# Scores and maxima of three attentions on row halves of TensorE, with a compact query operand and rows of maxima added by VectorE

## The chip, the cores and the metric

The kernel runs on the 8 NeuronCores of one Trainium2 chip. Every core does the same work on another half of a batch's queries, without talking to the others. The metric is the device time of the slowest core, in microseconds (us). PE is TensorE, DVE VectorE, ACT ScalarE, POOL GpSimd, SP SyncE.

## What is computed

x has 4 batches of 256 tokens by 128, ctx 4 batches of 512 tokens by 128. There are 16 heads of 8 dimensions everywhere.

```python
x = x + cross_attention0(layernorm(x), ctx, mask=key padding)    # queries and keys normed per head
x = x + ffn0(layernorm(x))      # self-attention over 256 tokens, norm, 8 experts top 2 (256 wide, relu), norm
x = x + cross_attention1(layernorm(x), ctx, ctx, mask=full query x key mask)
x = x + ffn1(layernorm(x))      # 8 experts top 1 (512 wide, gelu)

# each attention: p = softmax(q @ k.T * scale, masked); out = (p @ v) @ Wo + bo
```

## The kernel before

A core has 128 own queries. The first attention ("cross0", i = 0) is done for all 256 tokens of the batch against 512 keys, since the self-attention behind it needs them; the self-attention (i = 1) for 128 queries against 256 keys; the third ("cross1", i = 2) for 128 queries against 512 keys. Between them stand norms and the experts. Every engine has its own instruction stream, written out by hand, and waits on semaphores.

**Operands.** Scores are bf16 products. Queries and keys are split into three bf16 parts, and selection matrices place the parts of a head on 64 rows; a pair of heads, even and odd, makes 128. `Kop[i]` has one slot a pair, and `Qop[i]` one slot a head, in which the 64 rows of the other head are zero (GpSimd writes the zeros ahead, L344 `blank_q`). So a product over 128 rows gives one head. Row 0 of a half carries the mask of the keys (row `ROW_MASK`), row 32 (`ROW_MAX`) carries the row's maximum on the query side and -1 on the key side, so that the product gives score minus maximum. `build` (L963) issues the selection products, DVE and ACT copy them from PSUM (`build_keys` L458 and L680, `build_queries` L468 and L692; a unit's queries in two half-height copies).

**Units.** 16 heads are four units of four (`HU` = 4). For each unit: `max_step` (L1006) forms scores with queries on the partitions, DVE reduces them to maxima (L715, or L708 with the mask in cross1, then a copy L712); `max_rows` (L991) turns the maxima into rows of PSUM with one-column products; ACT copies the rows into the operand (`max_row` L478, two copies a unit). Then `score_bank` (L1030) forms the scores with keys on the partitions, in cross1 after a product of the mask (L1041); ACT takes the exponential (`exps`, L497); `value_tile` (L1050) multiplies by the values, four heads on four column strips of 32; ACT copies the result (`evacuate`, L503); `to_tokens` (L1065) turns it; DVE divides by the sum (`normalise`, L719).

**Order.** `attention(i)` on PE (L1131) begins with a hand-written start (L1076 to L1129) in which building and maxima alternate, and then goes through steps g: the score banks of a key tile, the maxima steps that are due (`made`, with `AHEAD`), the value products of an earlier step (`lag` 1 or 2). Maxima go through banks 0 to 3, scores through 4, 5 and for some 3 and 7, values through 6, rows through 7. In the last unit the earlier units are turned to tokens between the steps. ACT evacuates unit u-1 after the exponentials of step `lag`-1 of unit u. PE keeps its clock with filler products (`keep_warm` L910).

Of the kernel before, what the change touches and what calls it, by code (L numbers as in the profile page):

```python
# [13 lines left out]
P = 128  # L14
# [27 lines left out]
AHEAD = (2, 3, 2)  # L42
# [17 lines left out]
class Phase:  # L60


    def __init__(self, i, name, nq, nk, sem, shared, mask, exp_scale, build_banks):
# [4 lines left out]
        self.max_width, self.max_turns = (1, 3) if mask == "full" else (2, 2)  # L68
        self.max_steps = HU * self.qt * self.keys // (BANK * self.max_width)
        self.tile_banks = HU * nq // BANK  # L70
        self.score_banks = nk * self.tile_banks
        self.score_places = (4, 5, 3) if mask == "full" else (4, 5)
        self.lag = 3 - self.tile_banks
# [19 lines left out]
        self.max_done = s("max_done")  # L93
        self.max_col = s("max_col")
        self.row_ps = s("row_ps")
        self.row_ready = s("row_ready")
# [53 lines left out]
def build(nc, I, out):  # L150
    ctx = ExitStack()
    with ctx:
# [7 lines left out]
             Phase(1, "self", OWN, SQ // P, sem, heads, None, ISQ, (4, 5, 6, 7, 4, 5, 6, 0)),  # L160
# [4 lines left out]
        Qop = [sb(f"Qop{i}", [P, H, a.nq], BF16) for i, a in enumerate(A)]  # L165
# [28 lines left out]
        mst = sb("mst", [P, UNITS, 8], BF16)  # L194
# [44 lines left out]
        qblank = sem("qblank")  # L239
# [27 lines left out]
        halves = lambda u, j: slice(u * HU + j, (u + 1) * HU, 2)  # L267

# [11 lines left out]
        def score_bank_of(a, u, s):  # L280

            return (4, 5, 3, 7)[s % 4] if u == UNITS - 1 else a.score_places[(u * a.score_banks + s) % len(a.score_places)]

        def scores_before(a, n):

            places = [score_bank_of(a, *divmod(m, a.score_banks)) for m in range(n + 1)]
            return max((m + 1 for m in range(n) if places[m] == places[n]), default=0)

        def act_halves(a, u):

            return 2 if a.mask and (a.mask, u) not in (("key", 0), ("key", 2), ("key", 3), ("full", 0)) else 1

        def rows_step(a, u):

            return a.nk - 1 if u == 0 or a.nk == 2 else a.nk - 2
# [41 lines left out]
        def _(pool):  # L337
# [6 lines left out]
            def blank_q(i):  # L344

                G.memset(Qop[i][:].bitcast(F32), 0.0).then_inc(qblank, 1)

# [26 lines left out]
            blank_q(0)  # L374
# [8 lines left out]
            blank_q(1)  # L383
            blank_q(2)
# [22 lines left out]
        def _(act):  # L407
# [60 lines left out]
            def build_queries(i, u):  # L468

                a = A[i]  # L470
                act.wait_ge(qblank, a.turn)
                act.wait_ge(a.select_ps[1], u + 1)
                for j in range(act_halves(a, u)):
                    rows = slice(HALF * j, HALF * (j + 1))
                    S.activation(Qop[i][rows, halves(u, j), :], build_bank(a, u, a.key_banks)[rows], ACT.Identity,  # L475
                                 bias=special[1][rows, :]).then_inc(a.act_op[1], 1)

            def max_row(i, u, j):  # L478

                a = A[i]  # L480
                act.wait_ge(a.row_ps, u + 1)
                row = slice(HALF * j + ROW_MAX, HALF * j + ROW_MAX + 1)
                S.copy(Qop[i][row, halves(u, j), :], PS[row, 7, 0:2 * a.nq].rearrange("p (h q) -> p h q", h=2)).then_inc(a.row_ready, 1)  # L483

            def exps(i, u, k):

                a = A[i]
                if k == 0:
# [5 lines left out]
                for s in range(k * a.tile_banks, (k + 1) * a.tile_banks):  # L494
                    n = u * a.score_banks + s
                    act.wait_ge(a.score_ps, n + 1)
# [852 lines left out]
```

## Time and profile before

| | us |
|---|---|
| median of 3 runs (lowest, highest) | 157.47 (156.82, 158.44) |
| span of the profiled execution, slowest core (core 4) | 155.6 |
| spans of the other cores | 148.1 to 154.7 |
| busy on the slowest core: PE, DVE, ACT, POOL | 136.3, 86.8, 85.7, 41.0 |

The profile has the span, from the first to the last instruction of the core; no total of that one execution is given beside it, and the median of the runs is 1.9 us above it. Matmuls overlap, and their ends are modelled, so a line's busy time is not the sum of its means. PEld is the load of weights. "Idle before" is how long the engine had nothing, and behind the arrow stands what ended it.

### The profile page before, as it was taken

Reading aid. Unit: us, or ns where it says so; the run is one execution under the profiler, and the core shown is the slowest. Engines: PE = TensorE matmul, PEld = TensorE weight load, DVE = VectorE, ACT = ScalarE, POOL = GpSimd, SP = SyncE. Lnnn points to the kernel's source line nnn. Section 1 sums busy time; section 2 is a strip of 40 time slices with the busy share of each in tenths; the row PEclk is TensorE's granted clock in tenths of the full one; section 3 lists DMA queues with packets and bytes.
Section 4 is the critical chain, followed back from the end, with each engine's and each line's share of the span. In section 5 each row is a group of like instructions: output and inputs, shape, how many; then the busy total and the mean of one; then the engine's idle time right before and its main releaser. Section 6 shows DMA issues by size and latency. Waiting matters only on the chain.

```text
span 155.6 us, 2967 instructions; the slowest of 8 cores (148.1 to 155.6 us)
## 1 busy us (share of the span) xinstructions
PE 136.3 (88%) x1124; PEld 81.6 (52%) x1134; DVE 86.8 (56%) x219; ACT 85.7 (55%) x200; POOL 41.0 (26%) x66
## 2 busy tenths in 40 slices
PE   7916989999999998978868899997879999999993
PEld 2506934453343334446644439962434555469993
DVE  4598279899987212326972337572868702342132
ACT  3231295568878996114679305602297786139850
POOL 8999105999995000010000010011000000010000
PEclk9999999999999999999999999999999999999999
DMA  4599910000002799970000000000000000000000
GB/s 126 112 229 261 322 58 2 4 2 2 0 14 91 130 137 354 390 277 0 4 0 0 4 0 0 0 4 0 2 0 0 4 2 4 0 0 0 4 0 17
DMA packets 7414, 9.95 MB, mean 64 GB/s; under 512 B 480, under 2 KB 4840, under 8 KB 7400
## 3 DMA queue, kind: packets, MB, share of 16 engines
q1 hardware_dynamic: 7400, 9.76, 22.8%
q8 instruction: 9, 0.15, 0.4%
q14 instruction: 5, 0.04, 0.1%
HBM read 9.30 MB, written 0.46 MB: 63 GB/s over the span
## 4 chain that ended last, share of the span: by engine, by line
PE 47%; issue 23%; DVE 14%; ACT 10%; DMA 2%; POOL 2%; POOLq 0%; DVEq 0%; ACTq 0%
PE PS L1194 7%; PE PS L1203 6%; PE PS L977 5%; PE PS L1059 5%; DVE XN L629 5%; ACT prob L497 5%; PE PS L1046 4%; PE PS L1022 4%; PE PS L914 3%; ACT Qop L483 2%; DMA pack_fold<-in_fold 2%; DVE mst L715 2%; POOL rs L342 2%; PE PS L929 1%; DVE Qop L698 1%
## 5 line engine op out<-in xcount | busy, mean ns | idle before, releaser
L497 ACT ACTIVATE prob<-PS 128x512 f32<-128x512 f32 x56 | 31.6, 596 | 7.1 <-PE PS L1046 6.2
L715 DVE TENSOR_REDUCE mst<-PS 128x2 bf16<-128x1024 f32 (+1 forms) x20 | 23.6, 1219 | 3.1 <-PE PS L1022 3.0
L342 POOL TENSOR_TENSOR rs<-veps,minus_half 128x1 f32<-128x1 f32 (+1 forms) x5 | 2.9, 579 | 84.9 <-DVE veps L624 84.9
L914 PE MATMUL PS<-warm 128*128 128x512 bf16 x85 | 23.8, 401 | 1.5 <-POOL warm L362 0.9
L1059 PE MATMUL PS<-prob,Vop 128*32 128x128 f32 (+1 forms) x320 | 20.0, 326 | 1.7 <-ACT osb L503 0.8
L1046 PE MATMUL PS<-Qop,Kop 128*128 128x128 bf16 (+1 forms) x160 | 20.0, 242 | 1.6 <-ACT prob L497 0.5
L1046 PEld LDWEIGHTS PS<-Qop,Kop 128*128 128x128 bf16 x160 | 11.7, 98 | 11.6 <-ACT prob L497 5.1
L1022 PE MATMUL PS<-Kop,Qop 128*128 128x512 bf16 (+1 forms) x61 | 16.2, 352 | 1.1 <-DVE Qop L698 0.6
L725 DVE RECIPROCAL rden<-PS 128x4 f32<-128x4 f32 (+1 forms) x12 | 2.3, 190 | 22.4 <-PE PS L1070 22.4
L914 PEld LDWEIGHTS PS<-warm 128*128 128x128 bf16 x91 | 9.2, 106 | 8.0 <-issue 2.2
L544 ACT ACTIVATE hid<-PS,w1s 128x128 f32<-128x128 f32 x48 | 12.9, 378 | 0.4 <-PE PS L1194 0.4
L1203 PE MATMUL PS<-w2s,hid 128*128 128x128 f32 x96 | 12.6, 277 | 0.0
L1194 PE MATMUL PS<-xT,w1s 128*128 128x128 f32 x96 | 12.5, 277 | 0.0
L475 ACT ACTIVATE Qop<-PS,special_q 64x256 bf16<-64x256 f32 (+1 forms) x16 | 8.6, 535 | 6.8 <-PE PS L977 6.5
L708 DVE CUSTOM_DVE_ANT_0 junk<-PS,mask_qk 128x512 bf16<-128x512 f32 x16 | 10.5, 688 | 3.2 <-PE PS L1022 3.2
L1059 PEld LDWEIGHTS PS<-prob,Vop 128*32 128x32 f32 x320 | 6.6, 108 | 10.3 <-issue 5.6
L1203 PEld LDWEIGHTS PS<-w2s,hid 128*128 128x128 f32 x96 | 11.5, 192 | 0.3
L1194 PEld LDWEIGHTS PS<-xT,w1s 128*128 128x128 f32 x96 | 11.5, 192 | 0.0
L483 ACT CAST Qop<-PS 1x256 bf16<-1x256 f32 (+1 forms) x24 | 10.4, 435 | 1.8 <-PE PS L1002 1.2
L412 ACT COPY xT<-PS 128x256 f32<-128x256 f32 (+1 forms) x4 | 1.3, 319 | 17.5 <-PE PS L898 17.5
L389 POOL TENSOR_SCALAR Kop<-Kop,special_k 128x4096 bf16<-128x4096 bf16 x1 | 10.6, 10635 | 0.1
L806 DVE SCALAR_TENSOR_TENSOR XB<-PS,gweight,XB 128x128 f32<-128x128 f32 x14 | 4.9, 351 | 8.2 <-PE PS L1203 7.7
(173 smaller groups left out, 200.0 us busy)
## 6 DMA issues: line engine op xcount, KB each, us to landing
w1s<-in_w SPq DMA_DIRECT2D x1, 2064.0 KB, 11.5
w2s<-in_w SPq DMA_DIRECT2D x1, 2048.0 KB, 16.3
w1s<-in_w SPq DMA_DIRECT2D x1, 1032.0 KB, 9.7
w2s<-in_w SPq DMA_DIRECT2D x1, 1024.0 KB, 12.2
pack_middle_rows<-in_middle_rows SPq DMA_DIRECT2D x1, 520.0 KB, 9.0
pack_middle<-in_middle SPq DMA_DIRECT2D x1, 449.5 KB, 7.1
kept_k<-kparts SPq DMA_DIRECT2D x1, 384.0 KB, 3.4
Kop<-kept_k SPq DMA_DIRECT2D x2, 192.0 KB
```

The source lines that it names most:

```text
L389: G.tensor_scalar(Kop[2][:], Kop[2][:], special[0][:], None, ALU.add).then_inc(k2_blank, 1)
L483: S.copy(Qop[i][row, halves(u, j), :], PS[row, 7, 0:2 * a.nq].rearrange("p (h q) -> p h q", h=2)).then_inc(a.row_ready, 1)
L497: S.activation(prob[:, u % 2, s * BANK:(s + 1) * BANK], PS[:, score_bank_of(a, u, s), :], ACT.Exp, scale=a.exp_scale).then_inc(a.exp_done, 1)
L544: S.activation(hid[:, e % HIDDEN, f, :], PS[:, e % 4, f * P:(f + 1) * P], m.act, bias=w1s[i][:, e, m.ft * P + f:m.ft * P + f + 1]).then_in ...
L708: V.tensor_tensor_reduce(out=junk[:, at, :], in0=PS[:, at, :], in1=mask_qk[:], scale=1.0, scalar=LOWEST, op0=ALU.add, op1=ALU.max, accum_o ...
L715: V.tensor_reduce(mst[:, u, per * b:per * (b + 1)], PS[:, at:at + a.max_width, :].rearrange("p b (h k) -> p (b h) k", k=a.keys), AX.X, ALU ...
L914: mm(PS[:, bank, :], repeated(P), repeated(BANK), start=True, stop=True)
L1022: last = mm(PS[:, n % a.max_turns * a.max_width + bank, at:at + a.keys], Qop[i][:, u * HU + h, q * P:(q + 1) * P], Kop[i][:, (u * HU + h) ...
L1046: last = mm(PS[:, bank, c * a.nq:(c + 1) * a.nq], Kop[i][:, (u * HU + h) // 2, kt * P:(kt + 1) * P], Qop[i][:, u * HU + h, :], start=a.mas ...
L1059: last = mm(PS[32 * h:32 * h + 32, 6, 0:a.nq], Vop[i][:, kt, u * HU + h, :], prob[:, u % 2, (kt * HU + h) * a.nq:(kt * HU + h + 1) * a.nq] ...
L1194: last = mm(PS[:, e % 4, f * P:(f + 1) * P], w1s[i][:, e, f * P:(f + 1) * P], xT[:, 0:P], start=True, stop=True)
L1203: last = mm(PS[:, 4 + e % DOWNS, 0:D], hid[:, e % HIDDEN, f, :], w2s[i][:, e, f * D:(f + 1) * D], start=f == 0, stop=f == m.ft - 1)
```

## The change

`Qop[i]` gets one slot a pair, both heads on their own 64 rows, nothing zero. Scores and maxima are products over the 64 rows of the head, the even head's and the odd head's one after the other into different banks. Maxima go through "turns" of two banks, 0 and 1 or 2 and 3; the rows of maxima take a turn of their own. They are formed in all 128 partitions by a product with a 128-column operand `mst` whose other columns are zero (`mst` is blanked by GpSimd), and VectorE adds them to the query operand. The order of the turns is in `TURNS`. A step has now two score banks everywhere (even heads, odd heads) in banks 4, 5 and 7, so cross0 has 16 steps, the self-attention 4, cross1 8. All units are turned to tokens after the last step. ACT evacuates unit u-1 after step 1 of unit u (step 0 in the self-attention). Query copies are one instruction a unit, on DVE for unit 0 of cross0 and units 1 and 3 of the self-attention, else on ACT.

```diff
-AHEAD = (2, 3, 2)
+AHEAD = (6, 3, 4)
...
-        Qop = [sb(f"Qop{i}", [P, H, a.nq], BF16) for i, a in enumerate(A)]
+        Qop = [sb(f"Qop{i}", [P, PAIRS, a.nq], BF16) for i, a in enumerate(A)]
...
+        def rows_after(i, u):
+            return A[i].max_steps if i == 0 and u == 0 or u == UNITS - 1 else A[i].max_steps + 1
+        def turns(i):
+            a, order = A[i], []
+            for u in range(UNITS):
+                for b in range(a.max_steps):
+                    order.append(("max", u, b))
+                    for v in range(u + 1):
+                        if ("rows", v, 0) not in order and (u - v) * a.max_steps + b + 1 >= rows_after(i, v):
+                            order.append(("rows", v, 0))
+            return order
...
 # ACT
-                        if u and k == a.lag - 1:
+                        if u and t == min(1, a.steps - 1):
                             evacuate(i, u - 1)
-                S.copy(Qop[i][row, halves(u, j), :], PS[row, 7, 0:2 * a.nq].rearrange("p (h q) -> p h q", h=2)).then_inc(a.row_ready, 1)
...
 # DVE
+            def max_rows(i, n, u):
+                dve.wait_ge(a.row_ps, u + 1)
+                q = Qop[i][:, u * HU // 2:(u + 1) * HU // 2, :]
+                V.tensor_tensor(q, PS[:, n % 2 * 2, 0:2 * a.nq].rearrange("p (a q) -> p a q", a=2), q, ALU.add).then_inc(a.turn_done, 1)
+            OPERANDS_AFTER = ((0, 1, 2, 3), (0, 0, 1, 1), (0, 1, 2, 3))
+                for n, (what, u, b) in enumerate(TURNS[i]):
+                    if what == "max":
+                        maxima(i, n, u, b)
+                    else:
+                        max_rows(i, n, u)
+                    for v in range(1, UNITS):
+                        if n == OPERANDS_AFTER[i][v]:
+                            build_keys(i, v)
+                            build_queries(i, v)
...
 # PE
+            def turn_step(i, n):
+                what, u, b = TURNS[i][n]
+                at = n % 2 * 2
+                if n >= 2:
+                    pe.wait_ge(a.turn_done, n - 1)
...
+                if what == "rows":
+                    pe.wait_ge(a.turn_done, max(m for m in range(n) if TURNS[i][m][:2] == ("max", u)) + 1)
+                    for p in range(HU // 2):
+                        for q in range(a.qt):
+                            last = mm(PS[:, at, p * a.nq + q * P:p * a.nq + (q + 1) * P], mst[:, u, p * a.qt + q, :], identb[:],
+                                      start=True, stop=True)
...
+                    for j in range(2):
+                        last = mm(PS[:, at + j, c * a.keys:(c + 1) * a.keys], Qop[i][head_rows(j), pair, q * P:(q + 1) * P],
+                                  Kop[i][head_rows(j), pair, :], start=True, stop=True)
+            def score_step(i, u, t):
+                first = 2 * (u * a.steps + t)
+                pe.wait_ge(a.turn_done, TURNS[i].index(("rows", u, 0)) + 1)
+                for s in (first, first + 1):
+                    if s >= 3:
+                        pe.wait_ge(a.exp_done, s - 2)
...
+            def value_step(i, u, t):
+                pe.wait_ge(a.exp_done, 2 * (u * a.steps + t + 1))
+                if t == 0 and u:
+                    pe.wait_ge(a.o_ready, a.u0 + u)
...
             def start_cross0():
                 build_keys(0, 0)
                 build_queries(0, 0)
+                turn_step(0, 0)
                 build_keys(0, 1)
-                max_step(0, 0)
+                turn_step(0, 1)
                 build_queries(0, 1)
+                build(0, 2, 0)
                 pe.wait_ge(A[0].v_ready, A[0].nk)
+                turn_step(0, 2)
                 build(0, 2, 1)
                 build_queries(0, 2)
+                turn_step(0, 3)
                 build_keys(0, 3)
                 build_queries(0, 3)
+                turn_step(0, 4)
+                turn_step(0, 5)
...
+            STARTED = (6, 3, 4)
+                turned_to = STARTED[i]
+                steps = [(u, t) for u in range(UNITS) for t in range(a.steps)]
+                for g, (u, t) in enumerate(steps):
+                    score_step(i, u, t)
+                    wanted = AHEAD[i] + (g + 1) * len(TURNS[i]) // len(steps)
+                    if g + 1 < len(steps):
+                        wanted = max(wanted, TURNS[i].index(("rows", steps[g + 1][0], 0)) + 1)
+                    while turned_to < min(wanted, len(TURNS[i])):
+                        turn_step(i, turned_to)
+                        turned_to += 1
...
+                    if g:
+                        value_step(i, *steps[g - 1])
+                value_step(i, *steps[-1])
+                keep_warm(WARM_END, 5)
+                for u in range(UNITS):
                     to_tokens(i, u)
```

The order of turns in cross0 is: four maxima turns and the rows of unit 0, then in each further unit its maxima turns, with the rows of unit 1 and 2 behind the first maxima turn of the next unit, and the rows of unit 3 last.

## Rows read from the trace of the kernel before

**Rows 1.** Windows, core 4: stretch, length, busy PE, PEld, DVE, ACT, POOL; clock; DMA share.

```profile
35.60:56.30 20.70, 19.45 (x185) 7.97 (x188) 14.26 (x14) 17.78 (x34) 12.77 (x7) 1.00 0.30 56
108.80:134.00 25.20, 23.11 (x276) 12.21 (x280) 13.99 (x50) 16.44 (x35) 0.00 (x0) 1.00 0.01 2
```

**Rows 2.** Costliest groups of the page: busy us, mean ns, idle before and releaser.

```profile
L497 ACT ACTIVATE prob<-PS 128x512 f32<-128x512 f32 x56 | 31.6, 596 | 7.1 <-PE PS L1046 6.2
...
L1046 PE MATMUL PS<-Qop,Kop 128*128 128x128 bf16 (+1 forms) x160 | 20.0, 242 | 1.6 <-ACT prob L497 0.5
...
L1022 PE MATMUL PS<-Kop,Qop 128*128 128x512 bf16 (+1 forms) x61 | 16.2, 352 | 1.1 <-DVE Qop L698 0.6
...
L483 ACT CAST Qop<-PS 1x256 bf16<-1x256 f32 (+1 forms) x24 | 10.4, 435 | 1.8 <-PE PS L1002 1.2
```

**Rows 3.** Timeline, start of cross0: start us, us, engine, instruction, count, idle before.

```profile
23.04 1.46 PE L977 MATMUL PS<-kparts,select_k 128*128 128x512 bf16 x6
...
24.42 0.38 PE L980 MATMUL PS<-key_special,mask_rows 1*128 1x512 bf16 x1
...
25.68 0.76 DVE L698 TENSOR_SCALAR Qop<-PS,special_q 64x512 bf16<-64x512 f32 x1 [0.22 <-PE PS L977]
...
27.11 0.61 PE L1022 MATMUL PS<-Kop,Qop 128*128 128x512 bf16 x2
...
30.03 0.68 DVE L688 TENSOR_TENSOR Kop<-PS,key_special 128x512 bf16<-128x512 f32 x1
...
30.62 2.35 DVE L715 TENSOR_REDUCE mst<-PS 128x2 bf16<-128x1024 f32 x2
...
35.63 0.33 PEld L1046 LDWEIGHTS PS<-Qop,Kop 128*128 128x128 bf16 x4 [0.53 <-ACT Qop L483]
```

**Rows 4.** Timeline, steps of cross0.

```profile
36.20 2.14 ACT L497 ACTIVATE prob<-PS 128x512 f32<-128x512 f32 x4
...
37.73 3.48 DVE L715 TENSOR_REDUCE mst<-PS 128x2 bf16<-128x1024 f32 x3
...
43.67 0.64 PE L1059 MATMUL PS<-prob,Vop 128*32 128x256 f32 x8
...
44.38 0.38 ACT L503 COPY osb<-PS 128x256 f32<-128x256 f32 x1 [0.36 <-PE PS L1059]
```

**Rows 5.** Timeline, end of cross0.

```profile
61.43 0.64 PE L1059 MATMUL PS<-prob,Vop 128*32 128x256 f32 x8 [0.39 <-ACT prob L497]
...
63.27 0.22 DVE L728 TENSOR_TENSOR att<-PS,rden 128x64 f32<-128x64 f32 x1
```

**Rows 6.** Timeline, self-attention.

```profile
77.88 0.40 PE L1046 MATMUL PS<-Qop,Kop 128*128 128x128 bf16 x4 [0.47 <-ACT Qop L483]
...
87.28 0.64 PE L1059 MATMUL PS<-prob,Vop 128*32 128x128 f32 x16 [0.32 <-ACT osb L503]
...
88.82 0.19 DVE L728 TENSOR_TENSOR att<-PS,rden 128x32 f32<-128x32 f32 x1
...
89.14 0.19 DVE L728 TENSOR_TENSOR att<-PS,rden 128x32 f32<-128x32 f32 x1
```

**Rows 7.** Timeline, cross1.

```profile
111.28 0.69 DVE L708 CUSTOM_DVE_ANT_0 junk<-PS,mask_qk 128x512 bf16<-128x512 f32 x1
...
111.89 0.69 DVE L708 CUSTOM_DVE_ANT_0 junk<-PS,mask_qk 128x512 bf16<-128x512 f32 x1
...
115.07 0.38 PE L1041 MATMUL PS<-mask_kq,identb 128*128 128x512 bf16 x1 [0.89 <-issue]
...
117.31 0.17 DVE L712 CAST mst<-mcol 128x4 bf16<-128x4 f32 x1
...
132.10 0.16 PEld L1059 LDWEIGHTS PS<-prob,Vop 128*32 128x32 f32 x8 [0.38 <-ACT prob L497]
```

**Rows 8.** Windows of core 0, columns as in rows 1.

```profile
10.00:17.00 7.00, 1.68 (x12) 1.49 (x10) 4.89 (x4) 0.83 (x2) 5.45 (x7) 0.77 1.01 274
17.00:23.00 6.00, 6.00 (x22) 2.67 (x20) 4.35 (x9) 4.64 (x9) 0.00 (x0) 0.70 0.50 171
```

More of the change, by code:

```diff
@@ L66, in __init__ @@
         self.qt, self.keys = nq // P, nk * P
[L68 to L73, printed above, removed]
+        self.max_steps = HU * self.qt * self.keys // (2 * BANK)
+        self.steps = HU * nk * nq // (2 * BANK)
+        self.step_tiles = nk // self.steps
+        self.own_banks = (4, 5, 7, 0, 1, 2, 3)
         self.key_banks = 0 if mask == "full" else HU // 2 * self.keys // BANK
@@ L278, in build_bank, with queries_on_vector, score_place @@
             return bank[:, 0:HU // 2 * a.nq].rearrange("p (a q) -> p a q", q=a.nq)
[L280 to L295, printed above, removed]
+        def queries_on_vector(i, u):
+            return (u == 0, u % 2 == 1, False)[i]
+        def rows_after(i, u):
[9 more added lines that the diff above has]
+            return order
+        TURNS = [turns(i) for i in range(3)]
+        def score_place(i, s):
+            return (4, 5, 7)[s % 3]
         block = ctx.enter_context(nc.Block())
@@ L989, in operands_ready, with head_rows @@
                     bank_left(a, u, b)
[L991 removed]
+            def head_rows(j):
+                return slice(HALF * j, HALF * (j + 1))
+            def turn_step(i, n):
                 a = A[i]
[L994 to L1004 removed]
@@ L1010, in max_step @@
                 if b == 0:
                     operands_ready(i, u)
-                if n >= a.max_turns:
-                    pe.wait_ge(a.max_done if a.mask == "full" else a.max_col, n - a.max_turns + 1)
-                    if n < 2 * a.max_turns:
-                        for w in range(a.max_width):
-                            operands_left(a, n % a.max_turns * a.max_width + w)
-                per = a.max_width * BANK // a.keys
-                for c in range(per):
-                    h, q = divmod(per * b + c, a.qt)
-                    bank, at = divmod(c * a.keys, BANK)
-                    last = mm(PS[:, n % a.max_turns * a.max_width + bank, at:at + a.keys],
-                              Qop[i][:, u * HU + h, q * P:(q + 1) * P], Kop[i][:, (u * HU + h) // 2, :], start=True, stop=True)
+                per = BANK // a.keys
@@ new lines, in score_step @@
+                for c in range(BANK // a.nq):
+                    kt, pair = divmod(c, 2)
+                    kt += t * a.step_tiles
+                    pair += u * HU // 2
+                    for j in range(2):
+                        last = mm(PS[:, score_place(i, first + j), c * a.nq:(c + 1) * a.nq], Kop[i][head_rows(j), pair, kt * P:(kt + 1) * P],
+                                  Qop[i][head_rows(j), pair, :], start=a.mask != "full", stop=True, skip_group_check=True)
+                        if c == BANK // a.nq - 1:
+                            last.then_inc(a.score_ps, 1)
@@ L1062, in value_tile @@
-                if kt == a.nk - 1:
+                for k in range(a.step_tiles):
+                    kt = t * a.step_tiles + k
+                    for h in range(HU):
+                        at = (2 * t + h % 2) * BANK + (2 * k + h // 2) * a.nq
+                        last = mm(PS[32 * h:32 * h + 32, 6, 0:a.nq], Vop[i][:, kt, u * HU + h, :],
+                                  prob[:, u % 2, at:at + a.nq], start=kt == 0, stop=kt == a.nk - 1)
+                if t == a.steps - 1:
                     last.then_inc(a.pv_done, 1)
```

230 lines of the change are left out of this document (69 added, 161 removed).

## The prediction

> **What bounds the kernel now.** I read the cores' spans first, then busy time by stretch, then the groups of instructions, then the timeline of the three attentions. The profiled core's span is 155.6 us; the median of the runs is 157.47, so 1.9 us lie around the span, and I add them back at the end. The page gives no total of its own for that execution.
>
> The change touches only the three attentions. In both long ones TensorE is the fullest engine: 19.45 of 20.70 us in the middle of the first, 23.11 of 25.20 in the third, with ScalarE at 86% and 65% and VectorE at 69% and 56%, at full clock [rows 1]. What it works on there is scores (L1046, 20.0 us), maxima products (L1022, 16.2) and value products; ScalarE works on the exponentials (L497, 31.6) and spends 10.4 us copying rows of maxima (L483) [rows 2]. So the reader should see a stage in which TensorE is the limit and the other two are close behind. The first attention's 16 steps take from 35.63 to the last value products at 61.43 [rows 3, 5], 1.6 us each.
>
> **Prices.** Two 512-column products take 0.61 us where one takes 0.38 [rows 3]; with further pairs in the stage that is 0.21 us of issue each and 0.17 us until the result lands. 256 and 128 columns I scale to 0.107 and 0.054. Six selection products begun at 23.04 have issued by 24.32, and the one-row product behind them starts at 24.42 [rows 3]: a change of array shape costs about 0.1 us. A 128x1024 reduce takes 1.22 us, and three in a row take 3.48, so they stand 1.13 apart; four exponentials take 2.14, 0.52 apart; an evacuation of the accumulated values takes 0.38 [rows 4]. The new addition of rows reads PSUM and a bf16 tile of 128x512, writes bf16: that is the form of L688, 0.68 us at 30.03 with the next instruction at 30.62 [rows 3], so 0.59 apart; for 256 columns I take 0.42.
>
> **What is removed.** If the even and the odd head of a pair run side by side, their issue time halves: scores (64x0.107+96x0.054)/2 = 6.0 us, maxima (48x0.21+16x0.107)/2 = 5.9 us of TensorE. ScalarE loses L483's 10.4 us and about 3.7 us of half-height query copies. Whether row halves overlap, no row shows. The nearest is the value products, where four heads on four column strips finish eight records in 0.64 us [rows 4], so they do overlap; I take the pair at half, and the other end of the range is no overlap at all.
>
> The Trainium skill, "TensorEngine Tiling (Array Packing)", section "Key Properties", says that changing the tiling mode drains TensorE, which speaks against this change: it adds switches between 128-row products (masks, rows of maxima) and 64-row ones. The 0.1 us above agrees in kind. By the rule alone the sum keeps these switches; it does not change its sign.
>
> **What is added and moved.** VectorE gets 12 additions (4x0.68+8x0.42 = 6.1 us), a small copy per two maxima in the third attention instead of one per four (4 more, 0.17 each plus a wait, 0.8 in all [rows 7]), and loses about 3 us of query copies. ScalarE's loss and TensorE's loss are real, but the new order sets who waits. Three places:
>
> (a) First attention, before the first score. TensorE now asks for query unit 0 in full from VectorE, which has it at 26.44 (25.68+0.76 [rows 3]), then the first maxima turn: reduce 26.94 to 28.15. Behind it on TensorE stand six key products and a mask product (1.7 us with two switches), so turn 1 issues at 28.5, reduce to 30.16. Only then VectorE copies the first half of key unit 1 (to 30.75); the products of key unit 2 use its bank and wait for that, so turn 2 issues at 31.5 and reduces to 33.2; turn 3 is behind more key and query products (33.6), reduce to 35.3. The product of the rows stands behind key and query unit 3: 36.3, addition 36.7 to 37.4, first score 37.45, against 35.63 [rows 3]: +1.8.
>
> (b) The steps. Let S be the start of a unit's first score. Unit 0 runs on VectorE: five reduces from 37.3, then the addition to 43.65: S(1) = 43.7. In unit 1 the next maxima turn is queued behind score S, so its reduce starts at S+0.64 and the second at S+1.77. ScalarE does exponentials of steps 0 and 1 until S+2.6, and only then evacuates unit 0 (the change evacuates after step 1, before it was step 0), to S+2.95. TensorE's first value products of unit 1 need that evacuation, and everything else queues behind them: score of step 2 at S+3.55, ScalarE idle 1.1 us, third maxima turn read from S+4.2 where VectorE was free at S+2.9. Fourth reduce, addition: S(2) = S+7.2 = 50.9. Unit 2: two reduces, the same gap, the third to S+5.4, then product of rows (0.39) and addition: S(3) = S+6.6 = 57.5. Unit 3 has no reduces but the same gap: last value products at S+6.2 = 63.7, against 61.43 [rows 5]: +2.3, the 1.8 of (a) included. Before, three of four units were turned and normalised beside the steps; now all four come at the end. From last value products to the end of normalising took 2.1 us (61.43 to 63.49 [rows 5]); three more units at 0.43 add 1.3. First attention: +3.6.
>
> (c) Second attention: the query copy for unit 0 is one instruction and the first reduce starts 1 us earlier, but first score waits for two reduces, three copies and an addition: 78.8 instead of 77.88 [rows 6]. A unit then costs 2.3 us, and last value products come at 86.5 instead of 87.28; two more units to normalise at 0.32 apart [rows 6] take that back to -0.2.
>
> (d) Third attention. A maxima turn is two cells 0.61 apart plus the small copy: 1.42 us [rows 7]. The first scores wait for three turns and an addition: from 110.5, 3x1.42+0.4 gives 115.6 against 115.07 [rows 7]. A unit: two mask products 0.43, switch 0.1, scores 0.27 (S+0.8), next turn's reduce S+1.23, the following S+2.86, addition to S+4.7. Three units give 129.7 (before: some 1.1 us per bank, four banks a unit, 4.4). In the last unit the second step's exponentials end at S+3.8, the evacuation at S+4.05, and both value steps stand behind it, the last one starting at 134.2 with its end at 134.8; before, it began at 132.10 [rows 7] and was through 0.4 later: +2.3. Three more units to normalise: +1.0. Third attention: +3.3.
>
> Sum: 3.6-0.2+3.3 = +6.7 us: span 162.3, time 157.47+6.7 = 164.2. GpSimd's smaller blanks (query tiles) and the transfers of the third attention's keys come earlier and free nothing: nobody waits for them here; without that cover they would still be 2 us early.
>
> **Rivals.** (1) Faster: VectorE stays fed, because the waits of (a), (b) and (d) overlap with work that I placed in a row. If it is never starved, the first attention's reduces, additions and keys end at 26.94+16x1.13+4x0.59+3x0.67 = 49.4 and the last unit takes 5 more: 54.5, with the tail -5.6; the third is bound by TensorE, 8x(0.43+0.26+0.45+0.3)+8x0.21 = 13.2 from 115.6, with its tail -2.3; in all 149.5. My forecast holds 14.7 us more than that; if under 6 of these are real, it is faster. I put it at 153. For it: TensorE and ScalarE lose 12 and 14 us. Against: the waits follow from the order of the queues. (2) Half of these waits: 157.5, no difference to be told. (3) The pairs do not overlap: every score step and turn on the path keeps 0.2 us, five turns in (a), three or four pieces a unit, about +8: 172. The same page of the Trainium skill gives up to 2x for two row halves ("Theoretical Speedup"), which no run here shows. (4) The clock falls: with the pair at half cost TensorE is busy only 55% of a unit. On core 0 a stretch with TensorE busy 1.68 of 7 us had a mean clock of 0.77 and the next one 0.70 [rows 8]. At half clock a step of the first attention would issue 1.8 us instead of 0.9, about +9: 173.
>
> **How the numbers follow.** Forecast 0.60 (own range 160 to 168); faster 0.14; half the waits 0.12; no overlap 0.09; clock 0.05. A measurement of this kernel tells about 1% from no change. Faster by more than that 0.14, within 0.12, slower 0.74. The range 156 to 170 leaves out most of (1) and of (3) and (4).
>
> **What would show it.** Right: first score near 37.5 on a core that starts like this one, value products of steps 1 of units 1 to 3 waiting for the evacuation (L503's successor) for over a microsecond, VectorE idle after two reduces of each unit, no normalising inside the steps, and paired products at one product's length. Wrong: reduces standing 1.13 apart throughout, first scores before 36, or last value products of the first attention before 61.

## The result and the profile after

| | before | after |
|---|---|---|
| median, us (lowest, highest) | 157.14 (156.62, 158.44) | 169.41 (168.36, 170.51) |
| ratio to before, with interval | | 1.074 (1.066 to 1.082) |
| span of the slowest core, us | 155.6 | 167.9 (core 3) |

The change costs 12.3 us; 6.7 were forecast. Spans and granted clock of the cores:

```profile
core 0: 164.9 us, clock 0.948
core 1: 165.0 us, clock 0.906
core 2: 166.4 us, clock 0.948
core 3: 167.9 us, clock 0.917
```

The page of core 3, the slowest: busy time, the clock in 40 slices of the span, and five of the costliest groups (columns as in [rows 2]).

```profile
PE 133.7 (80%) x1102; PEld 77.0 (46%) x1102; DVE 85.6 (51%) x230; ACT 71.0 (42%) x169; POOL 38.1 (23%) x64
...
PEclk9999569999999978999965699999959999999888
...
L485 ACT ACTIVATE prob<-PS 128x512 f32<-128x512 f32 x56 | 30.4, 594 | 27.1 <-PE PS L1026 26.6
...
L1042 PE MATMUL PS<-prob,Vop 128*32 128x128 f32 (+1 forms) x320 | 20.4, 363 | 8.1 <-ACT osb L491 8.0
...
L692 DVE TENSOR_REDUCE mst<-PS 128x2 bf16<-128x1024 f32 x16 | 19.2, 1227 | 6.9 <-PE PS L1002 6.9
L1026 PE MATMUL PS<-Qop,Kop 64*128 64x128 bf16 (+1 forms) x160 | 12.5, 268 | 5.9 <-DVE Qop L703 5.0
...
L1002 PE MATMUL PS<-Kop,Qop 64*128 64x512 bf16 (+1 forms) x64 | 11.4, 377 | 1.6 <-DVE Qop L676 0.9
```

The promised savings are there: scores fell from 20.0 to 12.5 us, ScalarE from 85.7 to 71.0 (the copies of rows of maxima, 10.4 us [rows 2], are gone, and a unit's queries are one copy instead of two). But the exponentials (L485) waited 7.1 us for scores before [rows 2] and 27.1 now, the value products wait 8.0 us for the evacuation L491, the reduces 6.9 us for their products. And the clock row, on which every digit was 9 on the core profiled before, shows 5, 6, 7 and 8.

The start of cross0 on core 3:

```profile
25.76 0.39 PE L1002 MATMUL PS<-Kop,Qop 64*128 64x512 bf16 x2 [0.94 <-DVE Qop L676]
...
26.19 1.23 DVE L692 TENSOR_REDUCE mst<-PS 128x2 bf16<-128x1024 f32 x1 [0.57 <-PE PS L1002]
...
28.24 1.23 DVE L692 TENSOR_REDUCE mst<-PS 128x2 bf16<-128x1024 f32 x1 [0.81 <-PE PS L1002]
...
31.30 1.23 DVE L692 TENSOR_REDUCE mst<-PS 128x2 bf16<-128x1024 f32 x1 [1.24 <-PE PS L1002]
...
33.45 1.23 DVE L692 TENSOR_REDUCE mst<-PS 128x2 bf16<-128x1024 f32 x1 [0.33 <-PE PS L1002]
...
36.90 0.39 PE L1026 MATMUL PS<-Qop,Kop 64*128 64x256 bf16 x4 [0.46 <-DVE Qop L703]
```

Two products of 512 columns on the two row halves take 0.39 us together, where two over 128 rows took 0.61 [rows 3]: they do run side by side. But the four reduces stand 2.05, 3.06 and 2.15 us apart, not 1.13.

Unit 1 of cross0 on core 3, up to the first score of unit 2:

```profile
43.15 0.39 PE L1026 MATMUL PS<-Qop,Kop 64*128 64x256 bf16 x4 [0.68 <-DVE Qop L703]
...
43.80 2.39 DVE L692 TENSOR_REDUCE mst<-PS 128x2 bf16<-128x1024 f32 x2 [0.71 <-PE PS L1002]
...
45.70 0.38 ACT L491 COPY osb<-PS 128x256 f32<-128x256 f32 x1
...
46.23 0.64 PE L1042 MATMUL PS<-prob,Vop 128*32 128x256 f32 x8 [1.30 <-ACT osb L491]
...
46.80 0.39 PE L1026 MATMUL PS<-Qop,Kop 64*128 64x256 bf16 x4
...
47.45 2.41 DVE L692 TENSOR_REDUCE mst<-PS 128x2 bf16<-128x1024 f32 x2 [1.25 <-PE PS L1002]
...
50.51 0.39 PE L1026 MATMUL PS<-Qop,Kop 64*128 64x256 bf16 x4 [0.73 <-DVE Qop L703]
```

The reader should see one late copy on ScalarE (L491, behind four exponentials) hold the value products 1.30 us, and behind them the third turn, for which VectorE then idles 1.25 us.

The end of cross0 on core 3, from the first score of unit 3, and windows of the same core (columns as in [rows 1]):

```profile
57.41 0.39 PE L1026 MATMUL PS<-Qop,Kop 64*128 64x256 bf16 x4 [0.22 <-DVE Qop L703]
...
60.54 0.64 PE L1042 MATMUL PS<-prob,Vop 128*32 128x256 f32 x8 [1.51 <-ACT osb L491]
...
61.11 0.61 PE L1026 MATMUL PS<-Qop,Kop 64*128 64x256 bf16 x4
...
61.65 1.08 PE L1042 MATMUL PS<-prob,Vop 128*32 128x256 f32 x8
...
64.44 0.64 PE L1042 MATMUL PS<-prob,Vop 128*32 128x256 f32 x8 [0.16 <-ACT prob L485]
```

```profile
57.40:61.00 3.60, 1.81 (x24) 0.60 (x24) 0.28 (x1) 2.44 (x5) 0.00 (x0) 1.00 1.00 367
61.00:67.60 6.60, 5.78 (x49) 2.05 (x45) 1.45 (x8) 2.54 (x5) 0.00 (x0) 0.74 0.82 272
88.00:96.00 8.00, 7.37 (x76) 4.15 (x77) 1.84 (x10) 2.87 (x7) 0.00 (x0) 0.55 0.01 2
```

TensorE was busy 1.81 of 3.60 us at full clock, and in the stretch behind it part of the work runs at the lower level (1.2 GHz): eight value products take 1.08 us instead of 0.64. The last window lies in the self-attention: busy almost throughout, at a mean clock of 0.55.

Cross1 on core 3, the first mask products of units 0, 1 and 2:

```profile
121.94 0.59 PE L1018 MATMUL PS<-mask_kq,identb 128*128 128x512 bf16 x2 [1.42 <-DVE Qop L703]
...
127.80 0.60 PE L1018 MATMUL PS<-mask_kq,identb 128*128 128x512 bf16 x2 [1.09 <-DVE Qop L703]
...
132.64 0.60 PE L1018 MATMUL PS<-mask_kq,identb 128*128 128x512 bf16 x2
```

**Where the time went, by stretches.** I cut each core's trace at three marks of each attention: the first selection product, the first score, the first product on `att`. Medians over the 8 cores, us; the stretches left out (8.2, 4.5 and 15.0 between the attentions) are alike in all runs. When the first selection product starts varies between cores from 15.6 to 23.0 in the kernel before, and stands outside the table; the device time is that of the slowest core, so it holds more than the sum of these differences.

| | start 0 | cross0 | start 1 | self | start 2 | cross1 | tail | time |
|---|---|---|---|---|---|---|---|---|
| before | 12.6 | 27.95 | 6.1 | 11.5 | 6.4 | 18.45 | 21.9 | 157.1 |
| after | 14.6 | 30.75 | 7.1 | 11.3 | 7.4 | 22.25 | 22.65 | 169.4 |
| e1_evac | 14.6 | 26.6 | 7.1 | 12.05 | 7.7 | 22.0 | 21.9 | 163.1 |
| e2_fill | 14.6 | 30.3 | 7.1 | 11.1 | 7.3 | 22.1 | 21.9 | 165.3 |
| e3_tokens | 14.6 | 30.15 | 7.1 | 11.6 | 7.4 | 23.7 | 21.9 | 168.6 |
| e4_turn | 14.6 | 31.35 | 7.1 | 10.05 | 7.95 | 24.75 | 21.9 | 169.4 |
| e5_start | 11.4 | 30.5 | 7.1 | 11.5 | 7.35 | 25.15 | 21.9 | 166.1 |
| e8_evac_fill | 14.6 | 29.9 | 7.1 | 11.1 | 7.35 | 21.5 | 21.9 | 164.5 |
| e9_early | 14.6 | 30.9 | 7.1 | 9.1 | 6.8 | 22.6 | 21.9 | 164.3 |
| e11_four | 11.4 | 26.4 | 7.1 | 9.1 | 6.8 | 19.4 | 21.9 | 153.0 |
| e12_four_fill | 11.4 | 27.9 | 7.1 | 10.6 | 7.1 | 19.65 | 21.9 | 156.5 |
| e13_three | 11.45 | 27.0 | 7.1 | 9.1 | 6.8 | 20.05 | 21.9 | 154.6 |
| e14_four_unpaired | 11.4 | 26.45 | 7.1 | 9.1 | 6.8 | 18.55 | 21.9 | 153.3 |

A stretch with a part at half clock is longer and differs between cores: all eight cores of after have such a part in cross1, and it takes 22.1 us on some and 25.4 on others. In cross0 five of the eight have 3.4 us of it (30.7 to 31.1 us); the three at full clock take 30.1. In the self-attention only core 2 is at full clock (10.45 us).

### The profile page after: what moved, and what is told of

Its sections match the earlier page's. It is cut to its first block, busy times and chain, and to the rows that moved or that the text cites. A ratio compares the mean times of both kernels' runs of the same rounds, so it can differ in the third digit from the quotient of the medians.

```text
span 167.9 us, 2881 instructions; the slowest of 8 cores (164.5 to 167.9 us)
## 1 busy us (share of the span) xinstructions
PE 133.7 (80%) x1102; PEld 77.0 (46%) x1102; DVE 85.6 (51%) x230; ACT 71.0 (42%) x169; POOL 38.1 (23%) x64
## 4 chain that ended last, share of the span: by engine, by line
PE 40%; issue 23%; DVE 19%; ACT 6%; POOL 1%; POOLq 0%; DVEq 0%; ACTq 0%
PE PS L959 7%; PE PS L1163 7%; PE PS L1172 6%; DVE mst L692 6%; PE PS L1042 4%; PE PS L1026 4%; PE PS L897 4%; ACT prob L485 4%; PE PS L1002 2%; DVE mst L694 2%; DVE Qop L703 2%; POOL rs L345 1%; DVE XB L788 1%; DVE att L714 1%; DVE stats L594 1%
## 5 line engine op out<-in xcount | busy, mean ns | idle before, releaser
L485 ACT ACTIVATE prob<-PS 128x512 f32<-128x512 f32 x56 | 30.4, 594 | 27.1 <-PE PS L1026 26.6
L897 PE MATMUL PS<-warm 128*128 128x512 bf16 x91 | 27.3, 428 | 0.9 <-POOL warm L361 0.9
L692 DVE TENSOR_REDUCE mst<-PS 128x2 bf16<-128x1024 f32 x16 | 19.2, 1227 | 6.9 <-PE PS L1002 6.9
L1026 PE MATMUL PS<-Qop,Kop 64*128 64x128 bf16 (+1 forms) x160 | 12.5, 268 | 5.9 <-DVE Qop L703 5.0
L1042 PEld LDWEIGHTS PS<-prob,Vop 128*32 128x32 f32 x320 | 8.3, 120 | 15.5 <-ACT prob L485 11.6
L686 DVE CUSTOM_DVE_ANT_0 junk<-PS,mask_qk 128x512 bf16<-128x512 f32 x16 | 10.4, 689 | 6.5 <-PE PS L1002 6.5
L1026 PEld LDWEIGHTS PS<-Qop,Kop 64*128 64x128 bf16 x160 | 5.4, 102 | 18.1 <-issue 8.8
L1172 PE MATMUL PS<-w2s,hid 128*128 128x128 f32 x96 | 13.5, 291 | 0.0
L1002 PE MATMUL PS<-Kop,Qop 64*128 64x512 bf16 (+1 forms) x64 | 11.4, 377 | 1.6 <-DVE Qop L676 0.9
L959 PE MATMUL PS<-kparts,select_k 128*128 128x512 bf16 (+1 forms) x48 | 10.5, 357 | 1.6 <-DVE Kop L668 1.2
L386 POOL TENSOR_SCALAR Kop<-Kop,special_k 128x4096 bf16<-128x4096 bf16 x1 | 10.6, 10627 | 0.1
L462 ACT ACTIVATE Kop<-PS,special_k 128x512 bf16<-128x512 f32 x6 | 4.1, 687 | 11.9 <-PE PS L962 10.4
L1018 PE MATMUL PS<-mask_kq,identb 128*128 128x512 bf16 x16 | 5.2, 408 | 3.4 <-DVE Qop L703 2.5
## 6 DMA issues: line engine op xcount, KB each, us to landing
w1s<-in_w SPq DMA_DIRECT2D x1, 2064.0 KB, 11.5
pack_middle_rows<-in_middle_rows SPq DMA_DIRECT2D x1, 520.0 KB, 11.6
```

The lines of the kernel that those rows point to most:

```text
L386: G.tensor_scalar(Kop[2][:], Kop[2][:], special[0][:], None, ALU.add).then_inc(k2_blank, 1)
L485: S.activation(prob[:, u % 2, (2 * t + j) * BANK:(2 * t + j + 1) * BANK], PS[:, score_place(i, s), :], ACT.Exp, scale=a.exp_scale).then_in ...
L686: V.tensor_tensor_reduce(out=junk[:, at + j, :], in0=PS[:, at + j, :], in1=mask_qk[:], scale=1.0, scalar=LOWEST, op0=ALU.add, op1=ALU.max, ...
L692: V.tensor_reduce(mst[:, u, b, ROW_MAX:P:HALF], PS[:, at:at + 2, :], AX.X, ALU.max).then_inc(a.turn_done, 1)
L897: mm(PS[:, bank, :], repeated(P), repeated(BANK), start=True, stop=True)
L959: last = mm(build_bank(a, u, b)[:, c, :], select[kq][:, s, at + c, :], parts[i][kq][:, s, :], start=s == 0, stop=s == PARTS - 1 and not ma ...
```

## The experiments

The theory: the loss is one of order (late evacuation, late turns, the start of cross0, tokens at the end), with the clock as a second term. The rivals: the clock alone; the row halves themselves.

**The evacuation after step 0 (e1).**

```diff
-                        if u and t == min(1, a.steps - 1):
+                        if u and t == 0:
```

> The changed kernel with one edit: ScalarE evacuates unit u-1 after step 0 of unit u, not after step 1. Queue theory: in the first attention the value products of step 0 no longer wait 1.3 us for the evacuation, so units 1 and 2 shrink from 7.4 and 6.9 us to about 6 (VectorE's four reduces and one addition), unit 3 by 1.1; in the third attention the last unit shrinks by about 1.3. Sum -5, so about 164.5 where the changed kernel has 169.4, and the mean clock rises because TensorE idles less. Clock theory (TensorE's low clock alone makes the loss beyond the forecast, and the waits are hidden): less than 1 us.

Measured 163.09 us, 1.038 (1.035 to 1.042) to before: 6.3 us back (5.5 by the ratios), more than expected, and cross0 fell from 30.75 to 26.6. On cores at full clock it fell from 30.1 to 26.6, so 3.5 us there are the wait itself. The other 0.6 of the median is the half clock, which no core has in cross0 any more. The mean clock of a core did not rise (0.914 to 0.958), since cross1 has longer parts at half clock here on most cores. How the rest of the 6.3 us divides between waits and clock stays open. Core 3:

```profile
44.77 0.38 ACT L491 COPY osb<-PS 128x256 f32<-128x256 f32 x1
...
45.29 0.64 PE L1042 MATMUL PS<-prob,Vop 128*32 128x256 f32 x8
```

The value products no longer wait for L491. They start 1.4 us behind their unit's first ones (43.91); in the changed kernel it was 2.5 (43.69 to 46.23).

**Fillers in the waits (e2).** Filler products stand ahead of the wait of each unit's first score and of its first value step, and at the start of cross1; the order is unchanged.

```diff
+                if u and t == 0:
...
+                    keep_warm(FILL_SCORE[i], score_place(i, first))
                 pe.wait_ge(a.turn_done, ...)
...
+                        keep_warm(FILL_VALUE[i], score_place(i, 2 * u * a.steps + 1))
                     pe.wait_ge(a.o_ready, a.u0 + u)
```

> The changed kernel with filler products put where TensorE waits anyway: 3 before the first score of units 1 to 3 in each attention, 5 and 4 before the waits for an evacuation in the first and third, 10 at the start of the third. No wait is taken away. Clock theory: the stretches at half clock in the attentions go, mean clock on a core rises from 0.92 to 0.98 or more, and 4 to 5 us come back: 164.5 to 165.5. Queue theory alone: the waits stay, the time stays within 1 us of 169.4, or rises by the fillers that don't fit.

Measured 165.31 us, 1.052 (1.048 to 1.057), at a clock of 0.958 to 1.000. The clock row of the page:

```profile
PEclk9855599999999999999999999999999999999999
```

Behind the start of the kernel every slice of this core (0) is at full clock. So 4.1 us came back (3.3 by the ratios), and 8.3 us over before remain at nearly full clock: clock alone does not explain the loss, order alone neither. The 4.1 us are net of what the fillers cost where they did not fit: at full clock the self-attention takes 11.1 us with them and 10.45 without (core 2 of after). The clock's own share is then rather more than 4.1.

**Tokens between the steps of the last unit (e3).**

```diff
+                    if u == UNITS - 1:
+                        while turned < (0, 1, 2, 3)[min(t, 3)] if a.steps > 2 else turned < min(2, 2 * t):
+                            to_tokens(i, turned)
+                            turned += 1
```

> The changed kernel with one edit: in the last unit the units already evacuated are turned to tokens between the steps, as before the change, not all after the last step. Queue theory: normalising beside the steps gives back two or three units of 0.32 to 0.43 us in the first and third attention and little in the second: -1.5 to -2 in all, 167.5 to 168. Clock theory: within 0.5 us of the changed kernel, or faster only where the clock differs.

Measured 168.64 us, 1.073 (1.069 to 1.077): 0.8 us, no difference that can be told. Cross0 falls from 30.1 to 29.5 on cores at full clock; in cross1 stretches at half clock hide it.

**A turn earlier (e4).** Ahead of each unit's first score one more turn is issued, at the end of the step before, and one more at the starts of the self-attention and cross1.

```diff
-... TURNS[i].index(("rows", steps[g + 1][0], 0)) + 1)
+... TURNS[i].index(("rows", steps[g + 1][0], 0)) + 2)
-            STARTED = (6, 3, 4)
+            STARTED = (6, 4, 5)
```

> The changed kernel with one edit: one more maxima turn is issued before each unit's first score, so that VectorE has a reduce ready when it has added the rows. Queue theory: VectorE's gap of 0.6 to 0.7 us a unit in the first attention and 1.3 to 1.7 us a unit in the third goes. In the first two such gaps lie on the path (-1.2), in the third three (-3 to -4), in the second attention two (-1): -4 to -6 in all, 163.5 to 165.5. Rival (TensorE or ScalarE, not VectorE, sets the unit's length): under 1.5 us.

Measured 169.36 us, nothing gained where 4 to 6 us were expected. Core 3:

```profile
41.04 0.39 PE L1002 MATMUL PS<-Kop,Qop 64*128 64x512 bf16 x2 [0.66 <-DVE mst L692]
...
43.75 1.23 DVE L692 TENSOR_REDUCE mst<-PS 128x2 bf16<-128x1024 f32 x1 [1.03 <-PE PS L1002]
...
45.01 0.64 PE L1042 MATMUL PS<-prob,Vop 128*32 128x256 f32 x8 [1.29 <-ACT osb L491]
```

The turn now waits for its bank in front of the value products, the late evacuation is still there, and the steps that follow have no turn, so VectorE runs dry later. The self-attention, whose units have one step, gained 1.25 us (0.8 at full clock). The place in the queue counts, not being early.

**The start of cross0 in the order of before (e5).** Key unit 1 is built ahead of the first turn, and turn 4 ahead of query unit 3; VectorE copies key unit 1 ahead of its first reduce and key unit 2 one turn earlier.

```diff
-            OPERANDS_AFTER = ((0, 1, 2, 3), (0, 0, 1, 1), (0, 1, 2, 3))
+            OPERANDS_AFTER = ((0, -1, 1, 3), (0, 0, 1, 1), (0, 1, 2, 3))
...
+                if i == 0:
+                    build_keys(i, 1)
...
-                turn_step(0, 0)
                 build_keys(0, 1)
+                turn_step(0, 0)
...
                 build_keys(0, 3)
-                build_queries(0, 3)
                 turn_step(0, 4)
+                build_queries(0, 3)
```

> The changed kernel with the start of the first attention in the order of the kernel before: VectorE copies its half of key unit 1 ahead of the first reduce, TensorE issues the key products of unit 1 ahead of the first maxima turn, and the rows of unit 0 ahead of the query products of unit 3. Queue theory: from the first selection product to the first score 13.0 to 13.5 us, where the changed kernel has 14.6 and the one before 12.6; everything behind it unchanged, so -1.3, 168. Rival (the late first score is hidden, since VectorE's reduces set the length of the stage anyway): under 0.3 us.

Measured 166.13 us, 1.065 (1.048 to 1.082). The start takes 11.4 us where 13.0 to 13.5 were expected, 1.2 less than before: with the right order the compact operand's start is the faster one. The stretch, now 11.4 us on every core, shows the place. That the time fell by about as much as the stretch (3.3 and 3.2 us) is partly luck: cross1 took 2.9 us more in the median, with up to 13.7 us at half clock, and by the ratios, whose interval is wide here, the gain is 1.4.

**Both, evacuation and fillers (e8).** The edits of e1 and e2.

> The early evacuation and the fillers of the two former runs together. If waits and clock are two separate causes, the gains add where they lie in different stages: the first attention 26.6 us as with the early evacuation alone, the second 11.1 and the third 20.6 or less as at full clock, mean clocks 0.97 or more: 161 to 162. If the early evacuation alone already keeps the clock, 163 as with it alone.

Measured 164.49 us, 1.051 (1.033 to 1.070): 1.4 us above e1 alone, within the intervals, and not the 161 to 163 expected, a miss. Core 3:

```profile
43.39 0.38 ACT L491 COPY osb<-PS 128x256 f32<-128x256 f32 x1
...
43.70 1.26 PE L897 MATMUL PS<-warm 128*128 128x512 bf16 x5
...
44.90 0.64 PE L1051 MATMUL PS<-prob,Vop 128*32 128x256 f32 x8
```

The evacuation is done at 43.77; five fillers that used to lie in the wait for it now are the wait. Cross0 is at 29.9, not 26.6, and what self-attention and cross1 gain from the clock (0.9 and 0.5) does not make up for it.

**Masks and turn ahead of the wait for the added rows (e9).** The unit's first masks and its next turn are issued before TensorE waits for the addition.

```diff
+                    if t == 0:
+                        if a.mask == "full":
+                            score_masks(i, u)
+                        while turned_to < min(TURNS[i].index(("rows", u, 0)) + 2, len(TURNS[i])):
+                            turn_step(i, turned_to)
+                            turned_to += 1
                     score_step(i, u, t)
```

> The changed kernel with the next unit's maxima turn issued directly before the wait for the added rows, and in the third attention the two mask products before it, instead of all three behind the wait. The run with a turn one place earlier had moved the wait to the value step. Queue theory: VectorE has its next reduce at once, and the scores of a unit come 0.5 us sooner after the addition: first attention -1.2 for two units, second -1.5 as in that run, third -1.3 a unit for three units: 163 to 165 in all. Rival: the wait only moves again, and the time stays at 168 to 170.

Measured 164.27 us, 1.052 (1.039 to 1.065): the sum is as expected, its parts are not. The self-attention fell from 11.3 to 9.1 us (1.35 at full clock), the start of cross1 by 0.6, cross1 to 20.7 on cores at full clock; cross0, from which 1.2 us were expected, gained nothing. The late evacuation is not the reason: with it mended, in e13, cross0 takes 27.0, 0.4 more than in e1. Self-attention, core 0:

```profile
79.08 0.39 PE L1002 MATMUL PS<-Kop,Qop 64*128 64x256 bf16 x4 [0.48 <-issue]
79.29 0.41 DVE L703 TENSOR_TENSOR Qop<-PS,Qop 128x256 bf16<-128x256 f32 x1
79.62 1.22 DVE L694 TENSOR_REDUCE mst<-PS 128x4 bf16<-128x1024 f32 x1
79.76 0.23 PEld L1028 LDWEIGHTS PS<-Qop,Kop 64*128 64x128 bf16 x8 [0.56 <-DVE Qop L703]
```

VectorE goes from the addition straight into the next reduce.

**Even heads, then odd heads (e10).**

```diff
-                for c in range(BANK // a.nq):
...
-                    for j in range(2):
+                for j in range(2):
+                    for c in range(BANK // a.nq):
```

> The changed kernel with the score products of all even heads issued before those of the odd heads, so that neighbours use the same 64 rows; maxima stay paired. If pairing gives what I took (half), a score step of the first attention issues 0.43 us instead of 0.21 and its first bank is ready no later, so the exponentials start as soon and only TensorE's slack shrinks: within 1 us of 169.4, and TensorE idles less, so the clock may even hold better. If scores' issue is on the path of each step, 8 steps of ScalarE's chain in the third attention and 16 in the first take 0.1 to 0.2 each: +2 to +4.

Measured 168.17 us, 1.076 (1.064 to 1.088) to before, the same as after. Cross0 takes 30.1 us on cores at full clock, as in after. What this shows is less than I had meant it to; the last experiment tells why.

**Four edits together (e11).** Those of e1, e3, e5 and e9, no fillers.

> Four edits together: evacuation after step 0, the start of cross0 in the order of the kernel before, the turn and the masks ahead of the wait for the added rows, tokens of the earlier units between the steps of the last. Theory (the loss is a loss of order, in four places): each place gives back what it gave alone, so by segments the start of cross0 11.4 us, cross0 26.1, self-attention start 7.1, self-attention 9.1, start of cross1 6.8, cross1 19.5 to 20.5, all else as before (54.1): 134 to 135 against 138.1 for before by the same medians, so 153 to 155 us, ratio 0.975 to 0.99 to before. Rival (the row halves themselves cost, by switches or the clock): the edits do not add up, the time stays over 158 with the stretches between the switches unchanged. Rival (clock): the order is right but stretches of cross1 stay at half clock, 156 to 158.

(The stretches common to all are 49.6 us, not the 54.1 of this text; the table's sum for before is 132.6, so the difference expected is 2.5 us.) Measured 152.99 us against 156.53 for the kernel before, 0.981 (0.977 to 0.984): faster than both kernels. Alone the edits gave back 6.3, 0.8, 3.3 and 5.1 us by the medians, 15.5 in all; together 16.4. By the ratios it is 10.5 and 14.6, so the near equality is not exact. The stretches say it better: the start of cross0 is that of e5 (11.4), the self-attention and the start of cross1 are those of e9 (9.1, 6.8), cross0, at 26.4, is near that of e1. Each wait went in its own place. Windows of cross0 from the first score of unit 0 to that of unit 3, after (core 3):

```profile
36.90:57.40 20.50, 14.46 (x170) 5.25 (x170) 16.02 (x16) 13.56 (x26) 8.36 (x7) 1.00 0.53 113
```

and this kernel (core 0), then its page's group of value products and VectorE's timeline:

```profile
30.99:49.55 18.56, 14.86 (x172) 5.17 (x171) 16.07 (x16) 13.83 (x27) 12.10 (x7) 1.00 0.25 61
```

```profile
L1060 PE MATMUL PS<-prob,Vop 128*32 128x128 f32 (+1 forms) x320 | 19.6, 351 | 1.9 <-ACT osb L491 1.1
```

```profile
36.86 0.68 DVE L703 TENSOR_TENSOR Qop<-PS,Qop 128x512 bf16<-128x512 f32 x1
37.46 1.22 DVE L692 TENSOR_REDUCE mst<-PS 128x2 bf16<-128x1024 f32 x1
39.42 3.74 DVE L692 TENSOR_REDUCE mst<-PS 128x2 bf16<-128x1024 f32 x3 [0.74 <-PE PS L1004]
```

The same work of VectorE (16.0 us) in 18.6 us instead of 20.5: it is the fullest engine in both, now at 87% where it was at 78, TensorE at 80% where it was at 71. The wait for L491 fell from 8.0 to 1.1 us. The clock is not mended: every core still has 3.4 to 6.8 us at half clock around the beginning of cross1, which takes 18.4 to 18.5 us with 3.4 of it and 19.3 to 19.5 with 6.8.

**The same with fillers (e12).** Three ahead of each unit's wait for the addition, five twice at the start of cross1.

> As the run before it, with three filler products ahead of the wait for the added rows of each unit (none ahead of the value products) and five twice between the turns at the start of cross1. If part of cross1 or the self-attention is at half clock without them: 1 to 2 us under the run before, 152 to 154. If the clock is full there anyway, the fillers lie in waits and change nothing (within 0.5 us), or, where the waits are shorter than three products (0.65 us), add up to 0.3 us a unit: 1 to 2 us over.

Measured 156.45 us, 1.001 (0.998 to 1.005): 3.5 us slower than e11, where 2 was the most that was expected. Core 0:

```profile
37.86 0.82 PE L899 MATMUL PS<-warm 128*128 128x512 bf16 x3
38.62 0.39 PE L1034 MATMUL PS<-Qop,Kop 64*128 64x256 bf16 x4
```

The wait there was 0.2 us, the fillers take 0.76: half a microsecond in each of three units, 1.5 us in cross0 and 1.5 in the self-attention. The clock did rise (0.967 to 1.000, against 0.942 to 0.977), and the fillers took back what it gave: cross1, now at full clock on every core, takes 19.65 us; three cores of e14 below, at full clock without fillers, take 17.5.

**Without the tokens edit (e13).**

> As the first run without the tokens edit: all four units are turned to tokens after the last step. Alone that edit was worth 0.3 to 0.8 us by the segments and nothing that the time showed. If it adds here, this run is 1 to 2 us over the first one (tails of cross0 and cross1 longer by 0.4 to 0.6 us each at least); if the turning only moves the value products back, the same within 0.5 us.

Measured 154.56 us, 0.981 (0.976 to 0.987): 1.6 us over e11 by the medians. The stretches show 0.6 us in cross0 and 0.65 in cross1, the ratio to before shows nothing: below what the time can tell.

**The four edits, even heads before odd (e14).**

> The four edits, but the scores of the even heads all before those of the odd heads, so that no two score products of different row halves follow one another (the maxima stay side by side). In the changed kernel's own order this was worth nothing on the path (168.2 against 169.4), since the time lay in waits. Theory (once the waits are gone the halves count): eight score products take 0.6 us instead of 0.39, so 0.2 us a step, on the path where TensorE is the one that is late: up to 16x0.2 = 3.2 us in cross0 (26.4 to at most 29.6), 8x0.1 in cross1, so 154.5 to 157. Rival (ScalarE's exponentials and VectorE's reduces set the units even now): within 0.7 us of 153.0.

Measured 153.29 us, 0.978 (0.968 to 0.987): the same as e11, and not the 1.5 to 4 us over it that the theory had put on it. One step's four products in e11, in this kernel (core 0 of each) and over 128 rows in the kernel before (core 4):

```profile
41.26 0.39 PE L1030 MATMUL PS<-Qop,Kop 64*128 64x256 bf16 x4
```

```profile
42.14 0.40 PE L1030 MATMUL PS<-Qop,Kop 64*128 64x256 bf16 x4
```

```profile
38.63 0.61 PE L1046 MATMUL PS<-Qop,Kop 128*128 128x256 bf16 x4
```

In either order they take the same, against 0.61 over 128 rows. So the order within a step does not undo the gain, and e10 and e14 do not price the row halves: they say only that writing the heads alternately is not needed. A version with products over 128 rows in the good order was not tried; what the halves are worth by themselves stays open.

## Why the prediction was right and where it was wrong

The sign was right, and 169.4 lies in the range of 156 to 170, 0.6 us inside its end, but above the 160 to 168 that stood beside the likeliest case. The forecast was 5.2 us under the time, 5.6 under in the difference.

(a) *The start of cross0.* Forecast 14.4 us from the first selection product, reduces ending 2.01, 3.04 and 2.1 apart; measured 14.6, and 2.05, 3.06, 2.15 (core 3 itself took 15.8, as the half clock of the kernel's start reached into its stretch). Right; and e5 showed that the order alone caused it.

(b) *The steps.* Forecast periods 6.25, 7.2, 6.6; measured 6.25, 7.36, 6.90, with the wait for L491 that was forecast in each of units 1 to 3. Evacuation forecast to end at S+2.95, measured S+2.93; third turn read from S+4.2, measured S+4.30. With its tail the stretch was forecast 1.8 us longer than before; cores at full clock have 30.1, 2.15 more. What I did not see is how much hung on it: e1 took cross0 3.5 us down at full clock, 1.3 below before.

(c) *Self-attention.* Forecast 0.2 us less in all; at full clock (core 2: 10.5 us) it is level, with parts at half clock up to 2.2 us longer. On core 3 the first score came 7.1 us after the first selection product, 1.0 more than before, where 0.9 were forecast.

(d) *Cross1.* First mask forecast 6.8 us behind the first selection product (115.6 less 108.84), measured 6.83. This agreement is luck: the terms written there, 3x1.42+0.4 from 110.5, add up to 115.2 and not 115.6, which would make the whole forecast 163.7. What they leave out is about 0.3 us of waits between the three turns, which took 4.6 us and not 4.26, and 0.1 from the addition to the mask. Units forecast 4.7, measured 4.84 and 4.69 at full clock (the last from the mask at 137.33), 5.86 in the one that ran partly at half. Forecast +3.3; with the slow unit counted like the others, an estimate, about +3.5 at full clock.

So the terms of order, forecast at +6.7, sum to about +7.7 at full clock (2.0, 2.15, 0 and 3.5). The rest, 4 to 5 us, goes with the clock: e2 got 4.1 us of it back by the medians, 3.3 by the ratios, its fillers' own cost already taken off. About 0.8 of it lies behind the attentions, where the tail ran at 0.81. The division is one of medians; that of the slowest core by itself stays open.

*The step that failed* is in how the numbers follow. I had the clock as rival (4), "the clock falls", with TensorE busy only 55% of a unit, priced at about +9 with a chance of 0.05, and as an alternative to my forecast. It is not one: the clock fell beside the waits of (b) to (d), and went back up where they were filled (e2, but for 3.4 us on two cores) or removed (e1, in cross0 on all eight). It should have stood in the sum, with roughly half of that price, since the stretches at half clock are some 3 to 10 us long each. The 55% was off too: over the three units of cross0 from 36.90 to 57.40 TensorE was busy 14.46 of 20.50 us, 71%, and behind them the clock fell on five cores of eight all the same. The other rivals: pairs do overlap, so (3) is out; (1) and (2) needed VectorE fed, and it is nearly so only in e11.

That e11 is faster fits the sentence that TensorE's and ScalarE's losses are real, but does not show it: its 3.5 us under the kernel before are those of the compact operand and of a mended order together, and the kernel before with a mended order was not tried. Rival (1)'s 153 us is what the kernel gives with four waits removed, not as the change stands.

## What to carry to other kernels

A change that takes work off two engines can still lose if it moves a small copy or product behind a longer one in an in-order queue: here a 0.38 us copy a unit behind four exponentials instead of two cost 6.3 us of time, 3.5 of them as plain waiting in cross0. Follow each unit's critical buffer through every queue before believing the busy sums, and where a wait empties TensorE, put the clock into the same sum, not beside it. Fillers pay only while there is a wait to lie in; when the wait is mended they must go.

## What the hardware showed that I had not expected

- TensorE ran at half clock (1.2 GHz level) in parts of the attentions, at different moments on different cores: on core 3 it was busy 1.81 of 3.60 us at full clock, then the next 6.6 us had a mean of 0.74, while core 0, with the same waits, kept full clock through cross0.
- In the last experts of the changed kernel six cores show a clock of 0.81, neither of the two levels, for 3.3 to 12.8 us, while TensorE goes without a gap to its last product; no other trace here has it. The tail is 22.65 us as a median there, 21.9 before and in the variants of the table. What brings it stays open.
- Four score products over 64 rows take 0.39 us, side by side or half after half (0.40). The Trainium skill, "TensorEngine Tiling (Array Packing)", section "Theoretical Speedup", gives up to 2x for 64 rows; the pair of 512 columns agrees, 0.39 us against 0.61 with 0.17 of landing in each.
